# Weight loads and the trip of the maxima moved from SyncE's to ScalarE's queue, with two reorderings, in a one-core attention and FFN kernel

**Profiler page.** How to read it: one execution, slowest core, us unless ns; L and a number is a source line. 1 busy time by engine, 2 the same in 40 slices (tenths; PEclk the granted TensorE clock), 3 DMA queues, 4 the chain that set the end, 5 groups by cost and what they waited for, 6 DMA issues and landing times.

```text
span 2144.8 us, 46393 instructions
## 1 busy us (share of the span) xinstructions
PE 2119.8 (99%) x13016; PEld 1145.6 (53%) x13016; DVE 1767.1 (82%) x4086; ACT 1620.6 (76%) x2346; POOL 1164.6 (54%) x619
## 2 busy tenths in 40 slices
PE   7999999999999999999999999999999999999999
PEld 3455555555555555555555555555555555555555
DVE  7778777877888888888888888888888888888876
ACT  6877777777777777777777777777777777777644
POOL 3555555555555555555655565556555555555400
PEclk9999999999999999999999999999999999999999
DMA  7998888888898888888888788878978888889621
GB/s 176 184 168 160 158 155 157 163 152 160 160 162 156 158 165 154 162 160 164 156 163 159 153 162 162 164 154 166 159 155 157 158 162 156 161 161 159 118 60 39
DMA packets 1201900, 330.09 MB, mean 154 GB/s; under 512 B 1125232, under 2 KB 1201328, under 8 KB 1201840
## 3 DMA queue, kind: packets, MB, share of 16 engines
q1 hardware_dynamic: 1197696, 325.16, 79.8%
q10 hardware_dynamic: 4144, 4.19, 0.6%
HBM read 49.28 MB, written 4.26 MB: 25 GB/s over the span
## 4 chain that ended last, share of the span: by engine, by line
PE 93%; SPq 2%; DVE 2%; DMA 1%; ACT 1%; issue 1%; POOL 0%; ACTq 0%; DVEq 0%; POOLq 0%
PE o_ps L600 29%; PE s_ps L584 29%; PE u_ps L562 14%; PE u_ps L574 8%; PE u_ps L612 4%; PE o_ps L612 4%; PE s_ps L659 3%; SPq L327 1%; PE o_ps L781 1%; PE u_ps L781 1%; SPq L323 1%; DMA pT<-p_hl 1%; ACT prob L814 0%; DVE mx L1220 0%; DVE stage L1423 0%
## 5 line engine op out<-in xcount | busy, mean ns | idle before, releaser
L501 POOL TENSOR_TENSOR p_hl<-prob,p_hl 128x1024 f16<-128x1024 f32 x512 | 1091.7, 2132 | 836.6 <-ACT p_hl L823 835.5
L814 ACT ACTIVATE prob<-s_ps,nbias,cst 128x1024 f32<-128x1024 f32 x512 | 616.6, 1204 | 393.7 <-DVE nbias L1222 392.1
L1220 DVE TENSOR_REDUCE mx<-s_ps 128x1 f32<-128x1024 f32 x512 | 625.9, 1222 | 273.9 <-PE s_ps L584 267.8
L600 PE MATMUL o_ps<-pT,v 128*128 128x512 f16 x3072 | 745.9, 379 | 5.0 <-DMA pT<-p_hl 5.0
L584 PE MATMUL s_ps<-kT,qT 128*128 128x512 f16 x3072 | 746.6, 379 | 0.1
L823 ACT CAST p_hl<-prob 128x1024 f16<-128x1024 f32 x512 | 535.5, 1046 | 44.9 <-ACT prob L814 1.3
L600 PEld LDWEIGHTS o_ps<-pT,v 128*128 128x128 f16 x3072 | 300.1, 98 | 369.1 <-issue 8.8
L584 PEld LDWEIGHTS s_ps<-kT,qT 128*128 128x128 f16 x3072 | 295.1, 98 | 306.1 <-DVE kT L1202 0.5
L562 PE MATMUL u_ps<-xnT,w_hl 128*128 (+1 forms) x1518 | 368.9, 379 | 1.2 <-DVE w_hl L1144 1.2
L562 PEld LDWEIGHTS u_ps<-xnT,w_hl 128*128 128x128 f16 x1518 | 148.4, 98 | 180.6 <-issue 4.8
L574 PEld LDWEIGHTS u_ps<-w_hl,xnT 128*128 (+1 forms) x3048 | 180.8, 98 | 29.7
(11 more groups left out here) (121 smaller groups left out, 1574.1 us busy)
## 6 DMA issues: line engine op xcount, KB each, us to landing
w_raw<-w_qkv SPq DMA_DIRECT2D x132, 192.0 KB, 2.8
pT<-p_hl SPq DMA_TRANSPOSE x1024, 3.2
wo_raw<-w_out SPq DMA_DIRECT2D x64, 128.0 KB, 2.7
stage<-rows SPq DMA_DIRECT2D x64, 128.0 KB, 3.8
out<-acc SPq DMA_DIRECT2D x15, 256.0 KB, 2.1
acc<-x ACTq DMA_DIRECT2D x1, 2944.0 KB, 12.0
rows<-cst SPq DMA_DIRECT2D x64, 1.0 KB, 3.2
xnT<-stage SPq DMA_TRANSPOSE x47, 2.5
```

The lines of the kernel that those rows point to most:

```text
L501: nc.gpsimd.tensor_tensor(p_hl[:, i, LO, :], prob[:, i, :], p_hl[:, i, HI, :], ALU.subtract).then_inc(p_lo, 1)
L600: mm = nc.tensor.matmul(o_ps[c_par][:, :], v[:, par, a, t * P:(t + 1) * P], pT[:, c_par, b, t, :], start=m == 0, stop=m == len(PV) - 1)
L814: nc.scalar.activation(prob[:, i, :], s_ps[i % 2][:, :], ACT.Exp, bias=nbias[:, c:c + 1], scale=col(EXP_SC + head_par), accum_out=rsum[:, ...
L1220: nc.vector.reduce_max(mx[:, c:c + 1], s_ps[i % 2][:, :], X).then_inc(s_max, 1)
```

**Starting point.**

- measured time, median of 3 runs: 2147.9 us (2146.18 to 2148.03)
- profiled execution, own time: 2146.97 us
- profiled execution, span: 2144.8 us
- TensorE busy (PE): 2119.8 us, 99%
- VectorE busy (DVE): 1767.1 us, 82%
- ScalarE busy (ACT): 1620.6 us, 76%
- GpSimd busy (POOL): 1164.6 us, 54%
- granted TensorE clock: 1.00 throughout

**Task.**

```python
def _layernorm(x, axis=-1, eps=1e-05):
    m, v = jnp.mean(x, axis=axis, keepdims=True), jnp.var(x, axis=axis, keepdims=True)
    return (x - m) / jnp.sqrt(v + eps)

def _L0_attn_ref(x, w_qkv, w_out):                    # 16 heads of 128, one KV head for each
    qkv = (x @ w_qkv).reshape(b, s, 48, 128)
    q, k, v = qkv[:, :, :16], qkv[:, :, 16:32], qkv[:, :, 32:]
    logits = jnp.einsum('bkpsd,bktd->bkpst', q, k) * 128 ** -0.5
    attn = jax.nn.softmax(logits, axis=-1)
    combined = jnp.einsum('bkpst,bktd->bkpsd', attn, v)
    return combined.reshape(b, s, 2048) @ w_out

def _quantize(w):                                     # to -1, 0, 1
    gamma = jnp.mean(jnp.abs(w))
    return jnp.clip(jnp.round(w / (gamma + 1e-8)), -1.0, 1.0)

def _L0_ffn_ref(x, w1, w2, w3):
    x1, x2 = x @ _quantize(w1).T, x @ _quantize(w2).T
    return (jax.nn.sigmoid(x1) * x2) @ _quantize(w3).T

x = L0_attn_x                                         # (4, 1024, 256) f32
x = x + _L0_attn_ref(_layernorm(x), w_qkv, w_out)     # (256, 6144), (2048, 256)
x = x + _L0_ffn_ref(_layernorm(x), w1, w2, w3)        # (704, 256), (704, 256), (256, 704)
```

**Modification.** Four things are changed. The loads of the next heads' `w_raw` and `wo_raw`, from the body on, are issued by ScalarE, in slot 0 of an even round after that slot's cast `p_high`, where SyncE issued them at the start of the round. Both legs of the maxima's trip through DRAM are issued by ScalarE: out after the cast of slot 2, in after the cast of slot 3 (in the first four tiles out after the second, in after the third). In the first round VectorE makes the low part of the third head's weights in slot 2, ahead of the next weight maxima, and no longer in slot 3 behind them. In the last round TensorE makes the second hidden tile of the FFN ahead of the w_out products and no longer behind them.

```diff
--- before.py
+++ after.py
@@ -348,12 +348,6 @@
                 if i < CT - 2:
                     sp.wait_ge(p_lo, i + 1)
                     turn_low(0, i)
-                if i == 0:
-                    sp.wait_ge(w_max, 1)
-                    values_out(rows_of(0, 2), both(W_MAX, 0), max_out[0])
-                if i == 2:
-                    sp.wait_ge(max_out[0], 16)
-                    values_in(rows_of(0, 2), 2, max_in[0])
             for i in range(CT - 2, CT):
                 sp.wait_ge(p_lo, i + 1)
                 turn_low(0, i)
@@ -382,24 +376,14 @@
             def body(it, norms, first=False, pre=False, last=False, end=None):
                 for r in range(BODY):
                     g, n = BODY * it + r, 2 * it + r // 2
-                    if r % 2 == 0 and not (last and r == 2):
-                        sp.wait_ge(ident_set, 1)
-                        sp.wait_ge(w_split, n + 2)
-                        if not (first and r == 0):
-                            sp.wait_ge(wo_split, n)
-                        raw_load(1 - r // 2, (n + 3) % H)
-                        raw_wo(1 - r // 2, (n + 1) % H)
                     if last and r == BODY - 1:
                         for c, tile in norm_tiles(it, norms):
                             turn_rows(it, c, tile)
                         continue
-
-                    z, turn = 1 - r // 2, it + 1 + r // 2
                     if pre and r == 0:
                         sp.wait_ge(max_in[0], 16 * (it + 1))
                         sp.wait_ge(g_sum, 1)
                         values_out(sums, slice(G_SUM, G_SUM + 3), sum_out)
-                    maxima = r % 2 == 0 and not (last and r == 2)
                     for i in range(CT):
 
                         pvs, tiles = sp.compute_val(g), sp.compute_val(4 * g + 5 + i)
@@ -416,16 +400,6 @@
                         if r == BODY - 1 and i >= 1:
                             for c, tile in norm_tiles(it, norms)[i - 1:i]:
                                 turn_rows(it, c, tile)
-                        if i == 2 and maxima:
-                            sp.wait_ge(ident_set, 1)
-                            sp.wait_ge(w_max, n + 2)
-                            if pre and r == 2:
-                                sp.wait_ge(sum_in, 16)
-                            values_out(rows_of(z, 2), both(W_MAX, z), max_out[z])
-                        if i == 3 and maxima:
-                            sp.wait_ge(ident_set, 1)
-                            sp.wait_ge(max_out[z], 16 * turn)
-                            values_in(rows_of(z, 2), 2, max_in[z])
                         if first and (CT * r + i) % 2 == 1 and CT * r + i < 12:
                             ffn_half((CT * r + i) // 2)
                         if i == 0 and pre and r == 0:
@@ -674,13 +648,13 @@
                         pe.wait_ge(w3_ready, 1)
                         pe.wait_ge(s_exp, 4 * CHUNKS - 1)
                         hidden_tile(0, 0, 0, False)
+                        pe.wait_ge(s_exp, 4 * CHUNKS)
+                        hidden_tile(0, 0, 1, False)
                         pe.wait_ge(v_lo, V_UNITS)
                         pe.wait_ge(o_lo, g)
                         pe.wait_ge(wo_split, n + 1)
                         out_unit(par, 0, bank_b(r))
                         out_unit(par, 1, o_ps[(r + 1) % 2])
-                        pe.wait_ge(s_exp, 4 * CHUNKS)
-                        hidden_tile(0, 0, 1, False)
                         pe.wait_ge(acc_b, g - 1)
                         for part in range(PV_PARTS):
                             pv_part(par, r % 2, part, g)
@@ -870,11 +844,25 @@
 
             for u in range(FIRST_ALONE):
                 first_high(u)
+            def maxima_out(par):
+                act.dma_start(rows_of(par, 2).rearrange("(p j) -> p j", j=2), cst[:, both(W_MAX, par)]).then_inc(
+                    max_out[par], 16)
+
+            def maxima_in(par):
+                act.dma_start(spread[:, 0:2 * P], rows_of(par, 2)[None, :].broadcast_to([P, 2 * P])).then_inc(
+                    max_in[par], 16)
+
             for i in range(CT):
                 for u in UNITS_AT[i]:
                     first_high(u)
                 exponential(0, i, 0, i, early=True)
                 p_high(i, i, None)
+                if i == 1:
+                    act.wait_ge(w_max, 1)
+                    maxima_out(0)
+                if i == 2:
+                    act.wait_ge(max_out[0], 16)
+                    maxima_in(0)
 
             def magnitude(j):
 
@@ -899,6 +887,20 @@
                 for c, tile in norm_tiles(it, norms):
                     nc.scalar.activation(xn[:, c, :], acc_t[:, tile, :], ACT.Identity, bias=ln_t[:, c:c + 1],
                                          scale=ln_y[:, c:c + 1]).then_inc(tile_out, 1)
+
+            def raw_loads(it, r, n, first):
+
+                par, h, ho = 1 - r // 2, (n + 3) % H, (n + 1) % H
+                splits, wo_splits, h, ho = (act.compute_val(n + 2), act.compute_val(n) if not (first and r == 0) else 0,
+                                            act.compute_val(h), act.compute_val(ho))
+                act.wait_ge(ident_set, 1)
+                act.wait_ge(w_split, splits)
+                if not (first and r == 0):
+                    act.wait_ge(wo_split, wo_splits)
+                for k in range(KD):
+                    act.dma_start(w_raw[:, par, k, :].rearrange("p (t c) -> p t c", t=3),
+                                 wh_v[:, k, :, h, :]).then_inc(raw_in[par], 16)
+                act.dma_start(wo_raw[:, par, :], woh_v[:, ho, :]).then_inc(raw_in[par], 16)
 
             def body(it, norms, first=False, pre=False, last=False, end=None):
                 for r in range(BODY):
@@ -939,6 +941,21 @@
                             p_high(i, 4 * g + 4 + i, 16 * g + 16)
                         if CT * r + i == 10:
                             normalise(it, norms, first, pre)
+                        if r % 2 == 0 and not (last and r == 2):
+                            if i == 0:
+                                raw_loads(it, r, 2 * it + r // 2, first)
+                            if i == 2:
+                                done = act.compute_val(2 * it + r // 2 + 2)
+                                act.wait_ge(ident_set, 1)
+                                act.wait_ge(w_max, done)
+                                if pre and r == 2:
+                                    act.wait_ge(sum_in, 16)
+                                maxima_out(1 - r // 2)
+                            if i == 3:
+                                landed = act.compute_val(16 * (it + 1 + r // 2))
+                                act.wait_ge(ident_set, 1)
+                                act.wait_ge(max_out[1 - r // 2], landed)
+                                maxima_in(1 - r // 2)
 
             bodies(act, body)
             act.wait_ge(p_lo, 4 * CHUNKS - 2)
@@ -1348,7 +1365,7 @@
                         if i == 2 and not (first and r == 0):
                             o_low((r + 1) % 2, g - 1)
 
-                        if r % 2 == 0 and i == (3 if first and r == 0 else 1) and not last:
+                        if r % 2 == 0 and i == (2 if first and r == 0 else 1) and not last:
                             split_low(par, n + 2)
                         if r % 2 == 1 and i == 0:
                             split_wo_low(par, n + 1)
```

**Forecast.** TensorE was taken to bound the kernel, busy 2119.8 of 2144.8 us. The terms -1.4 - 1.2 - 2.5 + 2 = -3.1 us gave a forecast of 2144.8 us, range 2141.0 to 2151.0.

**After the run.** Run time stayed within half a per cent, up by 0.18%.

| | before | after |
|---|---|---|
| measured time, median of 17 runs each | 2147.5 us (2146.2 to 2148.6) | 2151.0 us (2148.8 to 2153.1) |
| ratio | | 1.0018, 95% interval 1.0011 to 1.0025 |
| profiled execution, own time and span | 2146.97, 2144.8 us | 2152.17, 2150.4 us |
| TensorE busy | 2119.8 us | 2122.4 us |

The change makes the kernel slower, by 0.18%.

The account below looks back on a forecast made before the run.

Parts of the forecast that it names:

- the three outcomes: Whole kernel's time: faster by over 0.2% (chance 0.28), within 0.2% (0.59), slower by over 0.2% (0.13).
- Relief of SyncE's queue: Where turned probabilities are late: SyncE losing load issues and two maxima transfers returns about half of 5.0 us, -2.5 us.
- ScalarE in the start: At the start, ScalarE's added issues hold up TensorE: +1 us for the maxima and +1 us for the loads.
- Third head's low part: In the start, the earlier split takes away TensorE's wait for the third head's w_hl, -1.2 us.
- Last slot: At the end, a hidden tile fills the wait of the w_out products for the last o_hl, -1.4 us.
- The steady part: About 130 to 2000 us: despite moved loads, q's low part precedes v products by a microsecond or so, not three.
- The strongest counter-case: ScalarE's issues block longer, low part 0.2 us late in some 60 head turns, about 2157 us; no separate chance given.

**Why the forecast of a small gain was wrong.**

**Outcome and main cause.** The forecast was 2144.8 us, 3 us faster, at most 2151.0 us; the kernel took 2151.0 us against 2147.5, slower by 0.18% (interval 0.11 to 0.25%). The likeliest of the three outcomes (0.59) was a change of less than 0.2%, and it came, but by luck: the sign is the other one, and costs made it that the sum did not hold. The cause is the move of the loads and the maxima to ScalarE's queue: with the two reorderings alone the ratio was 0.9996 (0.9987 to 1.0005), against 1.0018 with the move as well. The move costs in two ways. Its transfers run beside the turns (DMA transposes) of the probabilities and make one land late just where TensorE waits for it: in the changed kernel one took 6.20 us from 56.39 us on, beside the 128 KB of maxima read back, and TensorE stood 2.70 us. With every transfer of the first 100 us put back to SyncE, the next head's weight loads stretched a later turn to 6.51 us, and TensorE stood 4.35 us. And ScalarE, whose program has the wait for that landing ahead of its next cast, lost 1.72 us in the start to the landing of the maxima and their read back, which cost TensorE 1.74 us.

In the start of the changed kernel it is the maxima that do it. With the loads put back to SyncE TensorE still waited 3.1 us for the exponential and 2.98 us for a turn. With the maxima put back the first fell to 0.5 us, and a wait of 3.48 us for a turn, which the changed kernel does not have, came at 112 us beside the loads.

**Relief of SyncE's queue, taken as -2.5 us: this is the step that failed.** The waits for turned probabilities were read as a queue that issues too much, so fewer issues should have halved them; what the moved transfers do to the turns when they run beside them from a second queue was put at nothing. The waits rose from 5.0 to 7.2 us. The median landing of a turn rose from 3.4 to 5.6 us between 24 and 62 us and from 3.5 to 4.3 us up to 160 us. The kernel before had the warning: the DMA engines' share is 1.06 from 64 to 100 us and 1.00 to 160 us, against 0.84 from 160 to 600 us, and its turns already land later there (3.5 us against 3.2 between 400 and 800 us), so they seem to wait for the engines as well as for their issue. The waits of SyncE's queue in the kernel before say how far it is behind, from 100 to 160 us and then from 160 to 500 us:

```profile
SPq L414 <- POOL p_hl L501: 0.8, 2, 0.5
```

```profile
SPq L414 <- POOL p_hl L501: 41.4, 58, 0.9
```

From 100 to 160 us SyncE waits for only two low parts, 0.8 us, and finds the other tiles ready already. In one queue the loads then stood behind the turns that TensorE needed next (the loads at 109.16 us, the turn at 105.96 us), and the backlog that looked like a fault was what kept them there. ScalarE knows nothing of it: in the kernel in which it takes over at 104 us it issues the loads 0.8 us ahead of the last tile's turn, where they went out 3.2 us behind it. When those loads were cut from 384 to 48 KB a head, with the same issues, the turn's landing went from 6.51 to 4.41 us, the wait of 4.35 us became 2.23 us (0.63 us with the reorderings alone), and the time fell from 2151.4 to 2147.1 us. When they stayed whole but ScalarE took over only at 544 us, the time was 2147.8 us.

The Trainium skill, in DMA: Bandwidth & Descriptors, section Issuing engines are not separate DMA queues, says that transfers run on the same 16 DMA engines and interleave whichever engine starts them, and that issuing from several saves only the issue time. The runs here agree on the shared engines: the turn beside the loads landed 2.1 us earlier when the loads were thin, and the median landing of w_raw went from 2.8 to 3.9 us on the second queue. The issue time saved on SyncE was outweighed here by what the order in one queue had been worth.

**A term that the sum lacked: the clock.** TensorE's busy time rose by 2.6 us for the same matmuls. After the 2.70 us wait the granted clock was 0.77 and 0.81 in two stretches of 4 us, and the six matmuls behind it took 2.72 us in place of 1.46: 1.3 us. After the 4.35 us wait of the run above it was 0.57, close to the lower of the two levels (1.2 GHz of 2.4), and 24 matmuls took 2.66 us in place of 1.50. The four profiled kernels whose granted clock reads 1.00 throughout, the kernel before among them, had busy times of 2118.9 to 2120.8 us. So 1.3 to 1.6 of the 2.6 us are the clock by estimate, and the rest is within what such profiles differ by.

**ScalarE in the start, +2 us: right in kind.** The estimate put +1 us on the maxima and +1 us on the loads. TensorE's new waits for the exponential were 2.7 us, 1.74 of them behind the maxima's first trip; what cost there was more the landing that ScalarE had to wait for (it read back 5.1 us after the issue) than the issues (0.36 and 0.34 us). With the maxima back at SyncE these waits were 0.5 us, with the loads back 3.1 us: they are nearly all the maxima's, and the +1 us for the loads came out as 0.5 us.

**Third head's low part, -1.2 us: the wait went, the gain did not come.** Splitting the third head's weights a slot earlier was to end TensorE's wait for them. With the reorderings alone that wait is gone, but TensorE then stood 2.2 us for a turn at 59.5 us where it had stood 1.0 us at 60.2 us. Waits of the start were added up as if each stood alone; with one gone, TensorE came earlier to the next.

**Last slot, -1.4 us: right with the reordering by itself, lost again in the whole change.** A hidden tile of the FFN, moved ahead of the w_out products, was to fill their wait for the last o_hl. That wait is gone, and 0.3 us of issue is new. TensorE's idle time behind 2000 us fell from 4.9 to 3.7 us with the two reorderings alone, but only to 4.7 us in the changed kernel, where a wait of 1.0 us for a turn is new at 2002.7 us. The two reorderings together were worth 0.7 us by the medians, within the interval.

**The steady part: right, and the feared slowdown did not come.** The forecast was that q's low part would stay ahead of the v products by a microsecond or so. ScalarE lost 1.5 us on average to each head's loads, q's low part was ready 1.5 us ahead of the v products at about 1114 us, and TensorE's waits for low parts of q and k came to 0.6 us between 160 and 2000 us. The strongest counter-case was put at the wrong place: a late low part at each of some 60 changes of head, about 2157 us, and not a late turn in the start.

**What is open.** With only the maxima on ScalarE the ratio was 1.0015, with only the loads 1.0011, and the intervals overlap, so the shares are not told apart. Between 160 and 2000 us the idle time rose from 0.3 to 2.1 us. One of those waits (0.86 us at 567.3 us) follows a turn that took 7.4 us, with the 128 KB of maxima issued 0.05 us behind it, but no run isolated it.

The turn that TensorE awaited at 63 us in the changed kernel had 352 KB of w1 issued from SyncE at 59.10 us beside it as well as the maxima at 56.77 us; what each did to it no run tells apart.

The wait of 2.23 us that thin loads leave is not divided between the w_out load, still 128 KB, and the issues.

**What to carry to other kernels.**

Transfers taken off a queue that is behind do not vanish: on another queue they start earlier and share the DMA engines with what is left, so look at which transfer TensorE needs next and what will now start beside it (here a turn of 3.4 us became one of 6.5). Before moving issues to a compute engine, look for waits on a landing among them; the engine stands for the landing as well as for the issue. Where an engine is 99% busy, single idle stretches of the start are not a sum to collect: removing one moves the engine to the next wait of the same chain.

**What the runs showed that was not expected.**

A single long wait costs more than its length. The profiles with the longest waits behind 24 us had the lower clock at them: 2.70 us (clock 0.77, then 0.81 over 4 us each), 2.98 us (0.93, then 0.64), 3.48 us (0.59 over 4 us), 4.35 us (0.57 over 4 us); with 2.23 us, in two kernels, the clock stayed at 1.00. So a few loads issued at the wrong moment cost 4.35 us, and then 0.53 us more in the next six matmuls (1.99 us in place of 1.46) and 1.16 us in the 24 behind them (2.66 us in place of 1.50).

The granted clock does not record every slow stretch. It reads 1.00 in the first 24 us of each of these profiles, but there the same 12 matmuls of a projection took 3.47 us in the kernel before, 2.83 us in the one after and 2.75 us with the reorderings alone, and single ones up to 634 ns where 379 is the median. So busy times of two profiles can differ by 0.7 us before the first moved transfer goes out (31.94 us), and what the clock cost is better taken from the matmuls right behind the wait.

The issue of a transfer from ScalarE runs partly under the activation ahead of it: 1.85 us of issue cost it 1.48 us.
